# A decoder kernel: the close of its recurrence re-staged, the last stage's weight preparation and its output store moved

### Which function is being tuned?

```python
# fourth block, around its scan over time
q, k, v = silu(x @ Wq), silu(x @ Wk), x @ Wv
log_f = log_sigmoid(x @ Wf1 @ Wf2); gamma = -sigmoid(x @ Wgamma)
...                                             # the scan gives o
o = o * sigmoid(x @ Wog1 @ Wog2)
o = (o - mean(o)) * rsqrt(var(o) + 1e-5) * norm_w
x = layernorm(x + o @ Wo)
# sixth block
def fake_quant_weight(w):
    scale = max(abs(w)) / 127
    return clip(round(w / scale), -128, 127) * scale
def qat_lora_linear(x, W, b, A, B):
    return x @ fake_quant_weight(W).T + b + 2.0 * (x @ A.T) @ B.T
h = gelu(qat_lora_linear(x, W_fc, b_fc, A_fc, B_fc))
x = layernorm(x + qat_lora_linear(h, W_proj, b_proj, A_proj, B_proj))
```

### What does the change do?

recC becomes a function of its own that walks over bodies instead of pairs: a body takes three neighbouring tiles, each at another step (turning and first mean of tile n+1, first variance of tile n, output product and second mean of tile n-1, second variance of tile n-2), and ScalarE does both logarithms, both exponentials and both squares of a body one behind the other. The feed-forward stage's weights are loaded, quantised and completed within recC's bodies, in memory held until the end. The loads of Wo and norm_w move from recA to recC, and recA's engines wait for k's and q's weights, the folded weights and Wv separately. The feed-forward stage stores each tile when it is done. The diff leaves out changes of indentation; the names of waits are those of the kernel before.

```diff
 # recA
-                pe.wait_ge(loaded, LOADED)
+            def fold():
+                pe.wait_ge(fold_loaded, 16 * (4 + 4))
                 for s, (a, bb) in enumerate((("Wf1", "Wf2"), ("Wog1", "Wog2"))):
...
+            pe.wait_ge(kq_loaded, 16 * 2)
                 def project(n, s, key):
...
                     else:
+                    fold()
                         pe.wait_ge(folded, 3)
                     project(n, 2, "f")
...
+                if n == 0:
+                    pe.wait_ge(wv_loaded, 16 * 8)
...
 # VectorE of recA
-                dve.wait_ge(loaded, LOADED)
+            dve.wait_ge(fold_loaded, 16 * (4 + 4))
...
-                for c in range(C2):
-                    nc.vector.tensor_scalar(Wo[:, c, :], Wo[:, c, :], norm_w[:, c:c + 1], None, ALU.mult)
 # recC, replaced as a whole
+def recurrence_close(nc, X, ones_mean, ident, w, o_dram, g_dram, later):
+...
+        FOLD_BODIES = {5: 0, 6: 2, 7: 4, 8: 6}
+        LATER_LOADS = 16 * 8
+
+        @block.sync
+        def _(sp):
+            def load(n):
+                b = n % 2
+                sp.dma_start(O[b][:], o_dram.rearrange("(n j p) d -> n p j d", p=P, j=NT // P)[n]).then_inc(o_loaded[b], 16)
+                sp.dma_start(G[b][:], g_dram.rearrange("(c p) t -> p c t", p=P)[:, :, NT * n:NT * n + NT]).then_inc(o_loaded[b], 16)
+            load(0)
+            load(1)
+            for e in range(2):
+                for i in range(4):
+                    here, there = slice(64 * e + HD * i, 64 * e + HD * i + HD), slice(32 * i + HD * e, 32 * i + HD * e + HD)
+                    sp.dma_start(Wo[here], w["L1_attn_Wo"].rearrange("(c p) o -> p c o", p=P)[there]).then_inc(wo_loaded, 16)
+                    sp.dma_start(norm_w[here], w["L1_attn_norm_w"][there]).then_inc(wo_loaded, 16)
+            sp.dma_start(later.w_fc[:], w["L1_ffn_W_fc"].rearrange("(c p) f -> p c f", p=P)).then_inc(later_loaded, 16)
+            sp.dma_start(later.w_pr[:], w["L1_ffn_W_proj"].rearrange("(c p) f -> p c f", p=P)).then_inc(later_loaded, 16)
+            sp.dma_start(later.a_fc[:], w["L1_ffn_A_fc"]).then_inc(later_loaded, 16)
+            sp.dma_start(later.bt_fc[:], w["L1_ffn_B_fc"]).then_inc(later_loaded, 16)
+            sp.dma_start(later.a_pr[:], w["L1_ffn_A_proj"]).then_inc(later_loaded, 16)
+            sp.dma_start(later.bt_pr[:], w["L1_ffn_B_proj"]).then_inc(later_loaded, 16)
+            sp.dma_start(later.b_fc[:], w["L1_ffn_b_fc"]).then_inc(later_loaded, 16)
+            sp.dma_start(later.b_pr[:], w["L1_ffn_b_proj"]).then_inc(later_loaded, 16)
+...
+        @block.gpsimd
+        def _(pool):
+            pool.wait_ge(prepared, 2)
+            nc.gpsimd.partition_all_reduce(later.amax_all[:], later.amax[:], P, bass.bass_isa.ReduceOp.max).then_inc(amax_ready, 1)
+
+        @block.tensor
+        def _(pe):
+            def turn(t):
+                pe.wait_ge(o_loaded[t % 2], 32 * (t // 2 + 1))
+                if t >= 2:
+                    pe.wait_ge(resid, t - 1)
+                for c in range(C2):
+                    for j in range(NT // P):
+                        mm = nc.tensor.transpose(ps_o[t % 2][:, c, P * j:P * j + P], O[t % 2][:, j, P * c:P * c + P], ident[:])
+                mm.then_inc(o_turned, 1)
+
+            def first_mean(t):
+                pe.wait_ge(og_done, t + 1)
+                if t >= 1:
+                    pe.wait_ge(centred[0], t)
+                pe.wait_ge(fold_used, folds_by(t - 1))
+                for c in range(C2):
+                    mm = nc.tensor.matmul(ps_m[0][:], ones_mean[:], OG[t % 2][:, c, :], start=(c == 0), stop=(c == C2 - 1))
+                mm.then_inc(mean_psum[0], 1)
+
+            def first_var(t):
+                pe.wait_ge(squared[0], t + 1)
+                if t >= 1:
+                    pe.wait_ge(ln_done[0], t)
+...
+                for c in range(C2):
+                    for kk in range(C2):
+                        mm = nc.tensor.matmul(ps_o[t % 2][:, c, :], Wo[:, kk, P * c:P * c + P], ON[t % 2][:, kk, :],
+                                              start=(kk == 0), stop=(kk == C2 - 1))
+                mm.then_inc(o_psum, 1)
+
+            def last_mean(t):
+                pe.wait_ge(resid, t + 1)
+                if t >= 1:
+                    pe.wait_ge(centred[1], t)
+                pe.wait_ge(fold_used, folds_by(t + 1))
+                for c in range(C2):
+                    mm = nc.tensor.matmul(ps_m[1][:], ones_mean[:], R[:, c, :], start=(c == 0), stop=(c == C2 - 1))
+                mm.then_inc(mean_psum[1], 1)
+
+            def last_var(t):
+                pe.wait_ge(squared[1], t + 1)
+...
+            def folds_by(body):
+                return 2 * len([x for x in FOLD_BODIES if x <= body])
+
+            def fold(m, bank):
+                if m == 0:
+                    pe.wait_ge(later_loaded, LATER_LOADS)
+                if m < 4:
+                    c, half = divmod(m, 2)
+                    mm = nc.tensor.matmul(ps_m[bank][:], later.a_fc[:, P * c:P * c + P], later.bt_fc[:, NT * half:NT * half + NT], start=True, stop=True)
+                else:
+                    for h in range(2):
+                        k = 2 * (m - 4) + h
+                        mm = nc.tensor.matmul(ps_m[bank][:, D * h:D * h + D], later.a_pr[:, P * k:P * k + P], later.bt_pr[:], start=True, stop=True)
+                mm.then_inc(fold_ready, 1)
+
+            for n in range(FIRST, LAST + 1):
+                if n in FOLD_BODIES:
+                    pe.wait_ge(centred[1], n - 1)
+                    fold(FOLD_BODIES[n], 1)
+                if 0 <= n - 2:
+                    last_var(n - 2)
+                if n in FOLD_BODIES:
+                    pe.wait_ge(centred[0], min(n + 1, TILES))
+                    fold(FOLD_BODIES[n] + 1, 0)
+                if 0 <= n - 1 < TILES:
+                    outputs(n - 1)
+                if 0 <= n < TILES:
+                    first_var(n)
+                if n + 1 < TILES:
+                    turn(n + 1)
+                if 0 <= n - 1 < TILES:
+                    last_mean(n - 1)
+                if n + 1 < TILES:
+                    first_mean(n + 1)
+
+        @block.scalar
+        def _(act):
+            def square(which, t, out, src):
+                act.wait_ge(centred[which], t + 1)
+                nc.scalar.activation(out, src, ACT.Square).then_inc(squared[which], 1)
+
+            def log(which, t):
+                act.wait_ge(var_psum[which], t + 1)
+                if t >= 1:
+                    act.wait_ge(rstd_done[which], t)
+                nc.scalar.activation(lnv[which][:], ps_v[which][:], ACT.Ln, bias=epsb[:, 0:1]).then_inc(ln_done[which], 1)
+
+            def root(which, t):
+                act.wait_ge(ln_done[which], t + 1)
+                if t >= 1:
+                    act.wait_ge(on_done if which == 0 else x_done, t)
+                nc.scalar.activation(rstd[which][:], lnv[which][:], ACT.Exp, scale=-0.5).then_inc(rstd_done[which], 1)
+
+            act.wait_ge(eps_set, 1)
+            for n in range(FIRST, LAST + 1):
+                if 0 <= n - 2:
+                    log(1, n - 2)
+                if 0 <= n < TILES:
+                    log(0, n)
+                    root(0, n)
+                if 0 <= n - 2:
+                    root(1, n - 2)
+                if 0 <= n - 1 < TILES:
+                    square(1, n - 1, XSQ[:], XC[(n - 1) % 2][:])
+                if n + 1 < TILES:
+                    square(0, n + 1, OSQ[(n + 1) % 2][:], ON[(n + 1) % 2][:])
+...
+            def gate(t):
+                dve.wait_ge(o_loaded[t % 2], 32 * (t // 2 + 1))
+                dve.wait_ge(o_turned, t + 1)
+                nc.vector.tensor_tensor(OG[t % 2][:], ps_o[t % 2][:], G[t % 2][:], ALU.mult).then_inc(og_done, 1)
+
+            def first_centre(t):
+                dve.wait_ge(mean_psum[0], t + 1)
+                nc.vector.tensor_tensor(ON[t % 2][:], OG[t % 2][:], bc(ps_m[0][:]), ALU.subtract).then_inc(centred[0], 1)
+
+            def first_scale(t):
+                dve.wait_ge(rstd_done[0], t + 1)
+                dve.wait_ge(squared[0], t + 1)
+                nc.vector.tensor_tensor(ON[t % 2][:], ON[t % 2][:], bc(rstd[0][:]), ALU.mult).then_inc(on_done, 1)
+
+            def residual(t):
+                dve.wait_ge(o_psum, t + 1)
+                nc.vector.tensor_tensor(R[:], ps_o[t % 2][:], X[:, :, NT * t:NT * t + NT], ALU.add).then_inc(resid, 1)
+
+            def last_centre(t):
+                dve.wait_ge(mean_psum[1], t + 1)
+                nc.vector.tensor_tensor(XC[t % 2][:], R[:], bc(ps_m[1][:]), ALU.subtract).then_inc(centred[1], 1)
+
+...
+                nc.vector.tensor_reduce(later.amax[:, which:which + 1], W[:], AX.XY, ALU.max, apply_absolute_value=True).then_inc(prepared, 1)
+
+            def steps():
+                dve.wait_ge(amax_ready, 1)
+                nc.vector.tensor_scalar(later.qstep[:], later.amax_all[:], 1.0 / 127.0, None, ALU.mult).then_inc(prepared, 1)
```

(229 more changed lines are left out.)

1092 lines of the change are left out of this document (487 added, 605 removed).

### What does the profiler show before the change?

How to read it: one execution, slowest core, us unless ns; L and a number is a source line. 1 busy time by engine, 2 the same in 40 slices (tenths; PEclk the granted TensorE clock), 3 DMA queues, 4 the chain that set the end, 5 groups by cost and what they waited for, 6 DMA issues and landing times. The chain is left out here.

```text
span 3560.8 us, 77094 instructions
## 1 busy us (share of the span) xinstructions
PE 2445.2 (69%) x33266; PEld 1526.6 (43%) x33267; DVE 1781.0 (50%) x2424; ACT 1164.7 (33%) x1565; POOL 377.9 (11%) x243
## 2 busy tenths in 40 slices
PE   5752277875768864588865964666666476885997
PEld 2322166865334434366643533444444333442443
DVE  4671622258337653111124349888888234674122
ACT  3652122552435542133322541111111054442232
POOL 2771000000002111200022000000000000221000
PEclk9875598786979985799986986655555588897999
DMA  3224243100100005100012342111110110000001
GB/s 115 92 79 114 51 119 75 52 1 5 43 18 1 1 10 205 50 28 28 29 40 62 140 143 56 41 41 41 52 28 16 60 47 15 1 1 26 0 0 47
DMA packets 190361, 175.63 MB, mean 49 GB/s; under 512 B 26624, under 2 KB 162384, under 8 KB 189296
## 3 DMA queue, kind: packets, MB, share of 16 engines
q1 hardware_dynamic: 186992, 162.79, 14.8%
q0 software_dynamic: 3072, 8.39, 0.7%
HBM read 101.90 MB, written 69.21 MB: 48 GB/s over the span
## 5 line engine op out<-in xcount | busy, mean ns | idle before, releaser
L442 PE MATMUL recB_ps_scan<-recB_R,recB_ZT 32*32 32x16 f32 x8192 | 111.0, 229 | 163.0 <-DVE recB_R L630 114.6
L1640 PE MATMUL moeC_ps_h<-moe_W,top_x_stream 128*128 x320 | 150.0, 612 | 44.4 <-ACT top_x_stream L1691 44.4
L442 PEld LDWEIGHTS recB_ps_scan<-recB_R,recB_ZT 32*32 32x32 f32 x8192 | 102.1, 155 | 172.4 <-issue 165.7
L1739 DVE TENSOR_TENSOR top_x_stream<-moeC_ps_y,top_x_stream 128x256 f32<-128x256 f32 x40 | 17.0, 425 | 287.6 <-PE moeC_ps_y L1659 287.6
L586 DVE TENSOR_TENSOR recB_prod<-recB_aq,recB_decayed 128x1920 f32<-128x1920 f32 (+14 forms) x120 | 147.8, 1232 | 24.2 <-PE recB_ps_e L406 12.1
L406 PE MATMUL recB_ps_e<-recB_prod,recB_pick_head 128*32 128x224 f32 (+7 forms) x2048 | 124.4, 409 | 49.8 <-DVE recB_prod L586 41.8
L1659 PE MATMUL moeC_ps_y<-moe_W,top_x_stream 128*128 x640 | 146.4, 382 | 2.6 <-ACT top_x_stream L1704 2.6
L538 ACT ACTIVATE recB_U<-recB_ps_scan 128x256 f32<-128x256 f32 x64 | 24.5, 383 | 359.7 <-PE recB_ps_scan L442 359.7
L1659 PEld LDWEIGHTS moeC_ps_y<-moe_W,top_x_stream 128*128 128x128 f32 x640 | 122.7, 192 | 36.5 <-issue 21.5
L2915 PE MATMUL ffn_ps_h<-top_x_stream,ffn_w_fc 128*128 (+1 forms) x256 | 114.2, 600 | 0.6 <-DVEq L3010 0.6
L406 PEld LDWEIGHTS recB_ps_e<-recB_prod,recB_pick_head 128*32 128x32 f32 x2048 | 75.8, 157 | 87.5 <-issue 68.3
(11 more groups left out here) (495 smaller groups left out, 5705.4 us busy)
## 6 DMA issues: line engine op xcount, KB each, us to landing
moe_W<-in_L_ffn_w SPq DMA_DIRECT2D x16, 1024.0 KB
sorted_in<-top_zeros SPq DMA_DIRECT2D x1, 5120.0 KB, 27.6
top_x_stream<-sorted_in SPq DMA_DIRECT2D x40, 128.0 KB, 2.1
sorted_out<-top_x_stream SPq DMA_DIRECT2D x40, 128.0 KB, 1.7
top_x_stream<-in_x SPq DMA_DIRECT2D x1, 4096.0 KB
del_vb<-delA_vb SPq DMA_DIRECT2D x8, 512.0 KB, 2.7
del_q<-delA_y_q SPq DMA_DIRECT2D x8, 512.0 KB, 3.5
del_k<-delA_y_k SPq DMA_DIRECT2D x8, 512.0 KB, 4.3
```

Source lines behind the costliest of these rows:

```text
L442: mm = nc.tensor.matmul(ps_U[rows32(b), a, 64 * e + HD * i:64 * e + HD * i + HD], ZT[rows32(2 * odd + a), c // 2, :, 16 * e + 4 * i + b], ...
L1640: mm = nc.tensor.matmul(ps_h[q][:, 512 * n:512 * n + 512], rowsT[:, q, c, :], W1[:, ds(e, 1), c, 512 * n:512 * n + 512].rearrange("p e f - ...
```

### How fast was the old version?

| what | us |
|---|---|
| median of 3 runs | 3561.56 |
| profiled execution, its own time | 3563.42 |
| span of its trace | 3560.8 |
| busy: TensorE matmul, VectorE, ScalarE, GpSimd | 2445.2, 1781.0, 1164.7, 377.9 |
| stretch from the end of the scan (recB) to the last operation of recC | 2826 to 2991 |
| stretch from the barrier ahead of the feed-forward stage to its first tile's matmul | 3255.9 to 3288.6 |
| stretch from the issue of the output's store to the end | 3548.0 to 3560.8 |

### What was predicted before the run?

It took each changed place as bound by something exposed between stages. Four terms (start 12, close 12, feed-forward preparation 31, store 10) summed to 65 us: 3561.6 less 65 gave about 3497 us, range 3482 to 3515.

### What happened to the run time?

New time over old: 0.9777, so faster.

The changed kernel takes 3482.64 us (median of 4 runs, 3480.90 to 3483.65) against 3561.52 us before (4 runs, 3553.67 to 3562.92): a ratio of 0.9777, with a 95% interval of 0.9764 to 0.9790, or 79 us less. The span of the profiled execution went from 3560.8 to 3480.6 us.

A forecast was written before the change was run, and what follows sets the result against it.

The forecast's parts named there:

- the weights' preparation: Feed-forward stage: the 33 us ahead of its first tile vanish, nearly all serial; taken as 31 us.
- the recurrence's close: recC: bodies of 14 us save 35 us over seven, less about 15 fill and drain, 8 low-rank products; 12 us.
- the start of the recurrence: recA: k's product starts earlier once its weights alone are awaited, while the fold's copies become exposed; 12 us.
- the store: End of kernel: only the last tile's 512 KB remain, landing in about 2.7 us, against 13 us before; 10 us.
- the halved table loads: recC: ScalarE drops half its table loads in the new order; no separate size given.
- The other side: Lower clock in recC and feed-forward adds about 45 and 85 us, ending near 3625 us; slower by over 0.3%: 0.02.

### Why was the prediction right in its direction and too small by a fifth?

**The measured outcome.** The kernel became 79 us shorter, the forecast was 65. Four exposed stretches made it: the weights' preparation ahead of the last stage (33 us shorter), the recurrence's close (29 us shorter although it now holds that preparation), the start of the recurrence (14 us) and the store (9 us). The largest single cause is the order of work in the recurrence's close: with this order alone, in the kernel before, that stage fell from 165.5 to 131.7 us and the kernel by 31 us (25 to 38). Nearly as large is the move of the preparation, some 25 us net. The measured 3482.64 us lie 0.6 us inside the forecast's range of 3482 to 3515 us. That they lie inside it is luck: stretches that the change leaves alone drifted by 3.4 us the other way in the traces, more than these 0.6 us.

**The recurrence's close: the mis-sized term.** The prediction took 12 us: a body of 14 us, seven of which save 35, less 15 for fill and drain and 8 for the low-rank products. Measured were 29. The mechanism was right, as TensorE became the limit; the size of the body was wrong. It was set close to TensorE's 13.3 busy us a tile. But these 13.3 us had been read at a mean clock of 0.87, which the pairs' own gaps of 3.3 and 6.6 us kept low: with unused products in these gaps the clock rose to 0.95. In the filled bodies the engine ran at 1.00, needed 11.5 us and waited 0.7, so that a body took 12.2 us and a tile saved 7.1 and not 5. Of these 7.1 us, 5.3 are waiting that is gone (19.3 less 13.3, against 0.7) and 1.8 are busy time that shrank with the clock. Seven bodies thus save 50 us and not 35, which is nearly all of the miss. The low-rank products and what goes with them cost 4.8 to 5.3 us, not 8. Fill and drain were sized well: with the order alone the stage became 33.8 us shorter, 16 us less than the 50 of seven bodies, where 15 had been taken.

**Table loads were not the reason.** The prediction named the halved table loads as one thing that the new order brings. No gain of theirs shows here: the new order with all four loads a body kept bodies of 12.17 us and ended at a ratio of 0.9775, against 0.9777 for the change, and the old order with half its loads gained 2.4 us in the stage. Nor is the clock the reason by itself: the old order with TensorE kept busy through its gaps had a clock of 0.95 and gained 4.8 us of 33.8, and the most that the clock could give is some 14 us (1.8 us in each of eight tiles, an estimate). Neither of the two edits of the old order gained more than 0.3% of the kernel at the far end of its interval. What pays is that one tile's products fill another tile's waits. The clock comes with it. The Trainium skill, "TensorE: Matmul & The Clock Gate", section "HAM oscillation — how this bites in real kernels", tells of a matmul loop in which each wait for a transfer drops the clock anew, and advises restructuring the loop to keep it up. The trace agrees, though the waits here are for VectorE: the clock was 0.85 to 0.90 in the pairs and 1.00 in the bodies.

**The preparation.** The prediction took 31 us for it in the last stage. The stretch fell by 32.7 us; the stage's tiles then took 1.1 us longer, all of it in the first tile's products, which took 16.90 us at a clock of 0.82 where they took 15.76 us at 0.89: 31.6. Put back alone it made the changed kernel some 25 us slower. That VectorE's 18 us of it would fit its slack held: the bodies that quantise without a low-rank product take the same 12.17 us as bodies without preparation, and only TensorE's products lengthen a body, to 13.67 us.

**The start and the store.** For the start the prediction took 12 us, with the copies of the fold (the multiplied-out low-rank weights) exposed ahead of f's product. They were exposed, for 1.38 us, but the fold itself ran at the higher clock in 2.0 us instead of 3.8, having come behind two projections: 13.9 us. For the store it took 10 us; the end went from 13.6 to 4.4 us, 9.2. Neither was changed alone, and both are read from the traces. The runs fit them: with the preparation put back the changed kernel was 54 us shorter than the kernel before, with the new order alone 31, and the 23 us between them are the start and the store.

**The other side.** The prediction's way to a slower kernel was a lower clock in the close and in the last stage. The close ran at 1.00 in its bodies and at 0.90 over its whole length, against 0.85 before, and the last stage at 0.99 as before. The price of 45 us that the prediction put on the first of these follows from none of its rows: 11.5 us of products at 1.00 would be 23 us at half the clock, 9 us over its body of 14, some 63 us in seven bodies (an estimate).

### What carries over to other kernels?

Read a stage's busy time together with the clock it was granted: in a stage full of waits the busy time can be inflated too, and a better order is then not bounded by it (here 11.5 us a tile at a clock of 1.00, not 13.3 at 0.87). Where no engine is full and each step waits for the one before, give the engines steps of neighbouring tiles, and put the serial preparation of a later stage into the slack of the others; count the fill, the drain and the fullest engine's share of the preparation against it. Removing busy time from an engine that is waited for can be worth little while the chain through it keeps its other steps: 5.3 us less of ScalarE's time a pair shortened the old close by 2.4 us in four pairs.

### What did the runs show of the hardware that was not expected?

- A change of ScalarE between logarithm and exponential shows a table load of 1.28 us each time, in either order of the kernel. The length agrees with the Trainium skill, "ScalarE: Activation LUTs", section "What ACT_TABLE_LOAD costs", which gives about 1283 ns for the load. The 2.66 us that this section of the Trainium skill gives for a whole switch are not what the traces show: from the end of a logarithm to the start of the exponential behind it pass 1.31 us. The section "Table sets: the hidden batching unit" of the same page of the Trainium skill has a set with both functions, by which the pair of them would need one load; the traces of this kernel show two, and the measurement decides.
- An unchanged stretch of some 890 us, from the recurrence's first product for f to the end of its scan, took 888.9 and 901.1 us in two traces whose code is the same up to there, taken on two chips. These 12 us are more than the store by tile brought.
